# Last layer: slots named by one-hot products and filled by indirect reads; layer 3: masked keys as null keys

**Trace summary.** One profiled execution on the slowest core, in us unless ns is written; L12 is line 12 of the kernel. 1 busy time (PEld: TensorE's weight loads), 2 busy tenths in 40 slices (PEclk: granted clock), 3 DMA queues, 4 the chain that ended last, 5 costly groups with the idle time before them and its releaser, 6 DMA issues.

```text
span 1058.4 us, 16656 instructions
## 1 busy us (share of the span) xinstructions
PE 845.1 (80%) x5174; PEld 670.3 (63%) x5174; DVE 559.8 (53%) x1417; ACT 441.6 (42%) x1053; POOL 400.8 (38%) x395
## 2 busy tenths in 40 slices
PE   5989997999979867499399996599799950089991
PEld 3768875999857644268156665478577740089991
DVE  4078874455438773021568887434488862033334
ACT  3655554666546434136234443222555520044440
POOL 2334442111113437357234344400434445726651
PEclk9899998999999958599679999699799985589996
DMA  9720000000030001142400000000000001112314
GB/s 323 230 80 1 0 1 1 1 0 0 1 149 1 2 5 51 42 142 84 131 1 1 0 0 1 1 1 0 1 1 1 1 0 35 58 62 93 106 54 130
DMA packets 31961, 47.43 MB, mean 45 GB/s; under 512 B 3591, under 2 KB 22363, under 8 KB 31140
## 3 DMA queue, kind: packets, MB, share of 16 engines
q1 hardware_dynamic: 27556, 39.57, 11.5%
q0 software_dynamic: 4352, 7.18, 2.1%
HBM read 29.57 MB, written 18.94 MB: 46 GB/s over the span
## 4 chain that ended last, share of the span: by engine, by line
PE 64%; issue 12%; DVE 11%; POOL 6%; ACT 5%; DMA 3%; ACTq 0%; SPq 0%; POOLq 0%; DVEq 0%
PE PS L582 12%; PE PS L553 9%; PE PS L565 4%; PE PS L852 4%; PE PS L710 3%; PE PS L502 3%; POOL slots L1330 2%; PE PS L789 2%; PE PS L688 2%; POOL SM L1182 2%; PE PS L690 2%; PE PS L689 2%; PE PS L699 2%; PE PS L556 2%; PE PS L842 1%
## 5 line engine op out<-in xcount | busy, mean ns | idle before, releaser
L1245 POOL TENSOR_TENSOR PR<-PR,RI 128x616 f32<-128x616 f32 (+1 forms) x112 | 136.8, 1221 | 262.1 <-DVE RI L1479 262.1
L582 PE MATMUL PS<-VW,PT 128*128 128x128 f32 (+5 forms) x1120 | 155.5, 286 | 18.7 <-ACT PT L987 12.3
L582 PEld LDWEIGHTS PS<-VW,PT 128*128 128x128 f32 (+2 forms) x1120 | 135.4, 193 | 42.9 <-DVE ST L1440 16.1
L1456 DVE TENSOR_REDUCE MX<-PS 128x8 f32<-128x616 f32 (+1 forms) x112 | 89.4, 799 | 96.1 <-PE PS L553 56.4
L985 ACT ACTIVATE PT<-PS 128x512 f32<-128x512 f32 x112 | 66.8, 596 | 164.3 <-PE PS L569 164.3
L553 PE MATMUL PS<-G,XTB 128*128 (+3 forms) x320 | 113.8, 464 | 2.2 <-DVE PR L1467 2.1
L1770 DVE TENSOR_TENSOR HS<-PS,GS 128x384 f32<-128x384 f32 (+2 forms) x80 | 41.8, 530 | 113.4 <-ACT GS L1119 113.4
L1346 POOL DMA_INDIRECT made<-YS,ID x72 | 71.3, 991 | 79.8 <-ACT YS L1130 56.8
L1473 DVE TENSOR_REDUCE RS<-PR 128x8 f32<-128x616 f32 (+1 forms) x112 | 88.8, 792 | 10.3 <-ACT PR L993 6.3
L993 ACT ACTIVATE PR<-PR 128x616 f32<-128x616 f32 (+1 forms) x112 | 81.0, 723 | 26.3 <-DVE PR L1467 19.9
L1330 POOL DMA_INDIRECT slots<-RW,IX x64 | 62.5, 977 | 48.3 <-issue 48.3
(11 more groups left out here) (216 smaller groups left out, 1760.5 us busy)
## 6 DMA issues: line engine op xcount, KB each, us to landing
WS<-in_ew SPq DMA_DIRECT2D x8, 768.0 KB, 4.4
made<-XS SPq DMA_DIRECT2D x2, 2048.0 KB, 17.9
AW<-in_aw SPq DMA_DIRECT2D x2, 2048.0 KB, 7.6
RW<-made SPq DMA_DIRECT2D x16, 256.0 KB, 5.0
WS<-in_ew SPq DMA_DIRECT2D x8, 384.0 KB, 3.3
slots<-XS SPq DMA_DIRECT2D x1, 2580.0 KB, 22.5
XS<-slots SPq DMA_DIRECT2D x8, 322.5 KB, 3.2
slots<-XS SPq DMA_DIRECT2D x1, 2064.0 KB, 14.1
```

The source lines that it names most:

```text
L582: op = mm(acc, PT[0:m, c, :], VW[0:m, batch_of(t), hf * 5 + c, :], start=(hf == 0 and c == 0), stop=end)
L1245: g.tensor_tensor(p, p, RI[:, q, :].unsqueeze(2).to_broadcast([P, 8, KEYS[l]]), ALU.mult).then_inc(prob_ready, 1)
L1456: v.tensor_reduce(mx, scored(q), AX.X, ALU.max).then_inc(max_ready, 1)
```

**Old kernel.**

| | before |
|---|---|
| time, median of 3 runs | 1063.77 us (1062.14 to 1071.71) |
| the profiled execution | 1060.16 us, span 1058.4 us |
| busy: PE, DVE, ACT, POOL | 80%, 53%, 42%, 38% |
| chain that ended last: PE, issue, DVE, POOL | 64%, 12%, 11%, 6% |
| PE idle before L582, ended by the copy PT of L987 | 12.3 us in all, over 1120 matmuls |
| POOL, 32 indirect writes L1330 in layer 4 | 31.2 us busy, 22.5 us idle before them |

**Reference program.**

```python
# layer 3, attention (16 heads, 64 wide)
k, v = jnp.concatenate([nk, k], axis=2), jnp.concatenate([nv, v], axis=2)
sim = jnp.where(full_mask[:, None, None, :], q @ k.T, max_neg)
attn = jax.nn.softmax(sim, axis=-1)
...
# layer 4, feed-forward (E = 8, C = 640)
top_v, top_i = jax.lax.top_k(logits, 2)
pos = jnp.take_along_axis(jnp.cumsum(oh, axis=0) - 1, experts[:, None], axis=1)[:, 0]
kept = pos < C
slot = jnp.where(kept, experts * C + pos, E * C)
buf = jnp.zeros((E * C + 1, D)).at[slot].set(xf[tokens])
gu = jnp.einsum('ecd,efd->ecf', buf[:E * C].reshape(E, C, D), w12)
g, u = jnp.split(gu, 2, axis=-1)
yb = jnp.einsum('ecf,edf->ecd', jax.nn.silu(g) * u, w3).reshape(E * C, D)
ys = yb[jnp.minimum(slot, E * C - 1)] * (weights * kept)[:, None]
out = jnp.zeros((T, D)).at[tokens].add(ys)
```

**Modification.** In layer 4 the scatter, its zeroed table and the loads of slots go. The normalised rows are stored once to DRAM in token order. VectorE builds, for each tile and choice, a one-hot matrix of the place within 128 (LOWS) and a matrix of expert and tile with the token's number in it (PICKS), and 32 matmuls, added up in PSUM, give for each of the 40 slot tiles the token of each slot (SID, GID). GpSimd then fetches each expert's five tiles by indirect reads, two experts ahead, between the writes of outputs. The split of each expert's weights moves from GpSimd to VectorE, in two parts of each expert. In layer 3 the context of a masked key is set to zero and its key to the null key, GpSimd adding the latter to all keys at once; VectorE takes the masked keys' share out of each softmax sum, and the two matmuls of the mask go; the order of one update on VectorE moves. In all layers the copy of the transposed probabilities signals after its first four chunks (pte_ready) and again after the fifth (pte_last), and TensorE waits for each part by itself.

```diff
                     expert_weights(l, k, k)
-                sp.wait_ge(scattered, 16 * 2 * T * (ROUND[l] + 1))
-                for k in range(2):
-                    expert_slots(l, k, k)
+                if l == 1:
+                    sp.wait_ge(scattered, 16 * 2 * T)
+                    for k in range(2):
+                        expert_slots(l, k, k)
+                else:
+                    for b in range(B):
+                        sp.wait_ge(f_xn, T * 3 + (b + 1) * TPB)
+                        sp.dma_start(slots[3].rearrange("(t p) d -> p t d", p=P)[:, b * TPB:(b + 1) * TPB, :],
+                                     RW[:, 0, b * TPB:(b + 1) * TPB, :]).then_inc(x_table, 16)
                         e = e0 + k
-                        if more:
-                            sp.wait_ge(xs_turned, E * ROUND[l] + e + 1)
-                            sp.wait_ge(ids_ready, E * ROUND[l] + e + 1)
+                        if more and l == 1:
+                            sp.wait_ge(xs_turned, e + 1)
+                            sp.wait_ge(ids_ready, e + 1)
                             expert_slots(l, e + 2, k)
...
                                 pe.wait_ge(null_in, 1)
+                                pe.wait_ge(keys_shut, 1)
                         if h == g // 4:
...
                     for a, z in ((0, 512), (512, K8)):
-                        op = mm(flat[:, a:z], lhs[:, par, :], g[:, a:z], start=True, stop=(l != 2))
-                        if l == 2:
-                            mb = MB[:, :, :, :].rearrange("p b h k -> p b (h k)")[:, batch_of(t), a:z]
-                            op = mm(flat[:, a:z], ONEB[:, :], mb, start=False, stop=True)
+                        op = mm(flat[:, a:z], lhs[:, par, :], g[:, a:z], start=True, stop=True)
                     op.then_inc(score_ready, 1)
...
                            start=True, stop=True)
+                    wait(pe, pte_last, u0 + u)
                     x_next()
...
                     for c in range(5):
+                        if c == 4:
+                            pe.wait_ge(pte_last, u0 + u + 1)
                         m = rows_of(l, c)
...
                     mm(PS[:, 1, 0:T * E], ones, m, start=True, stop=True).then_inc(r_sums, 1)
+                if l == 3:
+                    for i in range(NP):
+                        pe.wait_ge(low_ready, i // TPB + 1)
+                        op = mm(PS[:, 2, 0:2 * E * NS], LOWS[:, i, :], PICKS[:, i, :, :, :].rearrange("p r e a -> p (r e a)"),
+                                start=(i == 0), stop=(i == NP - 1))
+                    op.then_inc(placed, 1)
                 if l == 2:
...
                         pe.wait_ge(x3_split, e + 1)
-                        pe.wait_ge(w3_split, e + 1)
+                        pe.wait_ge(w3_split, 2 * e + 2)
                     elif n == 0:
...
                     act.wait_ge(pt_ready, u0 + t * H + hf + 1)
-                    A(PT[:, 0:4, :], PS[:, 4, :].rearrange("p (c n) -> p c n", n=P), ACT.Copy)
+                    A(PT[:, 0:4, :], PS[:, 4, :].rearrange("p (c n) -> p c n", n=P), ACT.Copy).then_inc(pte_ready, 1)
                     m = rows_of(l, 4)
-                    A(PT[0:m, 4, :], PS[0:m, 5, 0:P], ACT.Copy).then_inc(pte_ready, 1)
+                    A(PT[0:m, 4, :], PS[0:m, 5, 0:P], ACT.Copy).then_inc(pte_last, 1)
...
                     g.tensor_copy(KV[:, :, B * NK:B * NK + 1], null_k.unsqueeze(1).to_broadcast([P, 8, 1])).then_inc(null_in, 1)
+                    pool.wait_ge(mask_made, 2)
+                    pool.wait_ge(p_ev, PREP0[2] + CHUNKS[2])
+                    k_all = KV[:, :, 0:B * NK]
+                    g.tensor_tensor(k_all, k_all, OFF[:, :, :].rearrange("p b k -> p (b k)").unsqueeze(1).to_broadcast([P, 8, B * NK]),
+                                    ALU.add).then_inc(keys_shut, 1)
                     pool.wait_ge(null_in, 1)
...
-            def split_expert(e):
+            def gather(e):
                 k = e % 2
-                pool.wait_ge(ws_in[k], 16 * (E // 2 * ROUND[3] + e // 2 + 1))
-                w = WS[:, k, 0:SPLIT3]
-                g.tensor_copy(WH3[:, k, :], w).then_inc(w3_hi, 1)
-                pool.wait_ge(w3_hi, e + 1)
-                g.tensor_tensor(WL3[:, k, 0:SPLIT3], w, WH3[:, k, :], ALU.subtract).then_inc(w3_split, 1)
+                if e >= 2:
+                    pool.wait_ge(xs_turned, E + e - 1)
+                for j in range(NS):
+                    i = e * NS + j
+                    g.indirect_dma_start(XS[:, k, j, :], None, slots[3][0:NTOK, :], bass.IndirectOffsetOnAxis(ap=GID[:, i:i + 1], axis=0),
+                                         bounds_check=NTOK - 1, oob_is_err=False).then_inc(xg_in[k], 16)
+
+            def gather_and_write():
+
+                pool.wait_ge(slots_named, 1)
+                pool.wait_ge(x_table, 16 * B)
+                gather(0)
+                gather(1)
+                for e in range(E):
+                    k = e % 2
+                    if e + 2 < E:
+                        gather(e + 2)
+                    for n, tiles in enumerate(GROUPS[3]):
+                        pool.wait_ge(ys_ready, GROUP0[3] + e * len(GROUPS[3]) + n + 1)
+                        for j in range(tiles):
+                            i = e * NS + sum(GROUPS[3][:n]) + j
+                            g.indirect_dma_start(made[3], bass.IndirectOffsetOnAxis(ap=SID[:, i:i + 1], axis=0),
+                                                 YS[:, output_buffer(3, k, n) + j, :], None,
+                                                 bounds_check=2 * NTOK - 1, oob_is_err=False).then_inc(y_out[k], 16)
                     g.tensor_copy(RW[:, 1, b * TPB:(b + 1) * TPB, 0:D], RW[:, 0, b * TPB:(b + 1) * TPB, 0:D]).then_inc(rows_copied, 1)
-                if l == 3:
-                    pool.wait_ge(e_down, DOWN2 + B)
-                    split_expert(0)
-                pool.wait_ge(slots_clear, 64)
+                pool.wait_ge(slots_clear, 48)
                 pool.wait_ge(r_idx, ROUND[l] + 1)
...
                     k = e % 2
-                    if l == 3 and e < E - 1:
-                        split_expert(e + 1)
                     pool.wait_ge(ids_ready, E * r + e + 1)
...
                     blocks3()
-                if l in (1, 3):
+                if l == 1:
                     scatter(l)
                     write_outputs(l)
+                if l == 3:
+                    gather_and_write()
...
                     dve.wait_ge(sum_ready, u0 + u + 1)
+                    if l == 2:
+                        b = batch_of(t)
+                        v.scalar_tensor_tensor(out=RS[:, q, :], in0=prview(l, ph * H + hf)[:, :, 0], scalar=NOFF[:, at(b, 1)], in1=RS[:, q, :],
+                                               op0=ALU.mult, op1=ALU.add).then_inc(less_ready, 1)
+                        dve.wait_ge(less_ready, u + 1)
                     wait(dve, prob_ready, u0 + u - 1)
...
                         shift(t, ph, hf)
+                        if l == 2 and hf == H - 1 and updating:
+                            end_update(done, before_by(l, ph, lag + 1) % 2)
                         if hf or not first:
                             begin_update(done, before_by(l, ph, lag + 1) % 2)
-                        if hf == H - 1 and updating:
+                        if l != 2 and hf == H - 1 and updating:
                             end_update(done, before_by(l, ph, lag + 1) % 2)
...
             counts = [0]
+
+            def slot_table():
+
+                pos = RK[:, 1, :, :].rearrange("p k t -> p (k t)")
+                chosen = RT[:, 1:3, :, :]
+                dve.wait_ge(cols_made, 2)
+                link(tt(RT[:, 3:5, :, :], chosen, RT[:, 7, :, :].unsqueeze(1).to_broadcast([P, 2, T, E]), ALU.mult))
+                link(v.tensor_reduce(RK[:, 1, :, :], RT[:, 3:5, :, :], AX.X, ALU.add))
+                link(v.scalar_tensor_tensor(out=GE, in0=iota[:, 0, 0:6].unsqueeze(1).to_broadcast([P, NP, 6]), scalar=float(P),
+                                            in1=pos.unsqueeze(2).to_broadcast([P, NP, 6]), op0=ALU.mult, op1=ALU.is_le))
+                link(v.tensor_reduce(PART, GE[:, :, 1:6], AX.X, ALU.add))
+                link(v.scalar_tensor_tensor(out=LOW, in0=PART, scalar=-float(P), in1=pos, op0=ALU.mult, op1=ALU.add))
+                link(tt(SEG, GE[:, :, 0:NS], GE[:, :, 1:NS + 1], ALU.subtract))
+                link(ts(SEGL, SEG, FIRST[:, 0:1], None, ALU.mult))
+                link(tt(SEGH, SEG, COLS[:, 0:NP].unsqueeze(2).to_broadcast([P, NP, NS]), ALU.mult))
+                for r, seg in enumerate((SEGL, SEGH)):
+                    link(tt(PICKS[:, :, r, :, :], chosen.rearrange("p k t e -> p (k t) e").unsqueeze(3).to_broadcast([P, NP, E, NS]),
+                            seg.unsqueeze(2).to_broadcast([P, NP, E, NS]), ALU.mult))
+                for i in range(0, NP, TPB):
```

(97 more changed lines are left out.)

**Forecast.** The prediction took the last layer's bare serial stretch to set the end and VectorE to become layer 3's bound. It summed 26 - 4 + 11 + 4 = 37 us gained, so 1027 us, between 1014 and 1043.

**Outcome.** The edit saved 3.9% of the run time.

| | before | after |
|---|---|---|
| time, median | 1063.9 us (4 runs) | 1021.69 us (4 runs, 1020.28 to 1028.22) |
| ratio, 95% interval | 1 | 0.9607 (0.9572 to 0.9642) |
| span of the profiled execution | 1058.4 us | 1020.3 us |
| busy: PE, DVE, ACT, POOL | 80%, 53%, 42%, 38% | 81%, 58%, 43%, 38% |

A forecast was written before the change was run, and what follows sets the result against it.

The forecast's parts named there:

- 26 us off the path of the last layer: Last layer, before the experts: transposes start near 899 us instead of 925.6, 26 us gained.
- 4 us lost in its experts: Last layer's experts: VectorE takes over the weight splits, about 2.7 us per expert, costing 0.5 us each, 4 us.
- 11 us in layer 3: Layer 3's attention: VectorE becomes the bound, leaving about 0.35 us gained in each of 32 units, 11 us.
- 4 us by the earlier signal: Copied probabilities: the earlier signal cuts into 12.3 us of waits on the second copy, 4 us gained.
- the table was put at 14 us: Last layer's token table: 10.7 us of VectorE element work plus small operations and last matmuls, some 14 us.
- five reads were put at 6.4 us: Last layer, ahead of the first expert: five indirect reads at 1.27 us each take 6.4 us.
- the landing of a read: Last layer, ahead of the first transposes: an indirect read lands in about 2.1 us, as an output write does.
- GpSimd's ten transfers per expert just fit: Last layer's experts: GpSimd issues ten transfers in 12.7 us, fitting 13.6 us per expert as the splits leave it.
- The way in which the change could have lost time: Last layer's experts: reads at 2.54 us make 152 us instead of 109, time 1070 us; chance of slower 0.03.

**Why the prediction was right, and where its terms were off.**

The prediction was 1027 us, a sum of 26 us off the path of the last layer, 4 us lost in its experts, 11 us in layer 3 and 4 us by the earlier signal; 1021.69 us was measured, 0.9607 of the time before (0.9572 to 0.9642). All four mechanisms were at work. The sum came this close partly by luck: the experts lost 2.7 us more than forecast and the signal alone gained 3.0 us more, and the 11 us of layer 3 came about in another way than forecast.

**The main cause is the shorter way to the last layer's first expert.** Before, all 32 indirect writes, 1.27 us each on GpSimd, had to be issued and landed, and then the slots be loaded; after, five indirect reads suffice. From the gate matmuls to the first transposes the stage fell from 58.4 to 33.0 us, 25.4 of the 38.1 us by which the spans differ. With the last layer's part alone this stage took 32.6 us and the kernel 1046.19 us (0.9839 of before). With five more reads asked for ahead of the first expert, the transposes came 6.9 us later. The forecast of 26 us was near because its terms were: the table was put at 14 us and took 13.3; five reads were put at 6.4 us and took 6.8; the landing of a read was put at 2.1 us, as that of an output write, and the transposes began 3.4 us after the last issue; 0.9 us between the table and the first read had no term. In all 24.3 us were needed where the terms add up to 22.5, which would have made it 27 us off the path; the rounding to 26 helped.

The table's price was worked out at 1.3 ns an element, from a reduce over 624 elements; the long operations were cheaper, 3.02 us for two of 1,280 elements and 4.91 us for eight of 512, which is 1.2 ns an element. The Trainium skill, "VectorE: DVE Perf Modes", in the section on the TRN2 errata of operations that read SBUF, has an fp32 tensor_tensor add of N elements at (N + 151) / 0.96 ns; by that an estimate is 1.49 us for 1,280 and 0.69 us for 512. The trace agrees, with 1.49 us for each of the two that make PICKS and 0.69 us for the subtraction of 128x512 in the weight split.

For the landing, "DMA: Bandwidth & Descriptors" of the Trainium skill, in the section on the anatomy of one DMA on the GpSimd path, puts a transfer at about 2.0 us and its bytes over 436 GB/s, an estimate of 2.15 us for a tile of 66 KB. The output writes here agree, with a median of 2.3 us; the first eleven indirect reads do not, with a median of 3.6 us, and the measurement decides.

**The loss in the experts was taken for 4 us and was 6.7.** The cause named was right: VectorE does the weight splits between products that TensorE waits for. An expert took 14.13 us instead of 13.33. With the same splits one and two steps earlier the expert was back at 13.33 us and the stage at 132.4 us, so the loss came not from the amount of work on VectorE but from its place: the second part stood between the last two products of an expert, and the next expert's first matmuls with the weights came 0.6 to 1.0 us later.

**That GpSimd's ten transfers per expert just fit was right.** They were put at 12.7 us by the issue rate. With the splits moved earlier on VectorE, GpSimd took 13.5 us for ten, almost without a wait, while an expert took 13.33 us: nothing was to spare. With the 3.4 us of splits put back on GpSimd an expert took 16.8 us and the kernel 0.9769 of the time before, where the whole change takes 0.9607. The way in which the change could have lost time, an indirect read that holds GpSimd twice as long as a write, did not come about: from issue to issue both take 1.3 us in the median.

**Layer 3: 11 us forecast and 11.2 us measured over its units, but by luck.** The step was that VectorE, with 0.56 us of slack per unit and a new operation of 0.19 us, becomes the bound, so that of the 0.6 us of mask matmuls only about 0.35 are gained in each of 32 units. The mechanism is right: with the null keys in place of the mask's matmuls, and nothing else changed, TensorE waits for VectorE. The size is not. A unit of the steady part gained 0.20 us, from 3.65 to 3.44, because the new operation takes 0.34 us of VectorE's time: it is 0.21 us long, and the next operation waits for its result. At that rate 32 units make 6.5 us. What filled the gap had no term in the forecast: the first six units took 16.3 us instead of 22.0, as TensorE stood at 1.00 of its clock there, where it had worked through the mask's matmuls at 0.50. The whole attention gained 13.5 us in the profile of the full change, 2.3 of them ahead of the first normalising, where before the change the clock stood at 0.50 and the mask's matmuls took 0.87 us a unit.

**The earlier signal was the worst-sized term: 4 us forecast, 7.0 us (4.1 to 9.9) measured alone.** The step that failed was to read the wait from the profile's idle times, 12.3 us in all, and to take a third. In layer 1 the trace shows TensorE as busy, 78.6 of 80 us, yet a unit fell from 3.00 to 2.85 us when the second copy was no longer waited for. Matmuls are shown with modelled ends that overlap the next start, so a wait of 0.17 us between the scores and the products of every second unit is hidden under them. What showed it was the distance from start to start in units of the same kind: 1.26 us between the scores and the products before, 1.09 with the signal alone.

**What stays open.** The three parts alone gained 17.1, 9.5 and 7.0 us, 33.6 in all, and together 41.8; the difference of 8.2 us is no larger than the intervals allow, and whether the parts help one another was not settled. Why the clock of layer 3's first units rose earlier without the mask's matmuls was not tested either.

**What to carry to other kernels.**

Where a scatter must be complete before the first consumer starts, count the transfers that stand ahead of that first consumer, not all of them: inverting the indices and fetching by reads took 27 of 32 transfers off the path here, at 9 us of extra index work on VectorE, even though the number of transfers grew. Work moved to an engine with spare time must be placed where that engine's next product isn't waited for; the same 2.2 us of splits per expert cost 0.8 us or nothing. And before work taken off one engine is counted as gain, look at the slack of the next engine, and price a new small operation there with the wait for its result: here 0.34 us, not 0.21. Where an average over a stage agrees with a forecast, look at its units: 0.35 us per unit was 0.20 in the steady part and the rest a faster start.

**What the runs showed of the hardware.**

The TensorE clock rises at different points in executions of the same stretch of code. In layer 4's attention, views by stretch (us, busy time and instructions of PE, PEld, DVE, ACT and POOL, granted clock, DMA share, GB/s) of the kernel before, and then of the kernel with the earlier signal alone:

```profile
755.00:765.00 10.00, 7.59 (x28) 4.80 (x28) 9.12 (x16) 5.12 (x12) 3.06 (x3) 0.50 0.00 1
765.00:775.00 10.00, 9.59 (x70) 7.59 (x69) 8.02 (x14) 5.18 (x13) 4.23 (x4) 0.95 0.00 0
```

```profile
755.00:765.00 10.00, 7.60 (x31) 3.87 (x29) 7.52 (x12) 5.25 (x11) 2.43 (x2) 0.50 0.00 1
765.00:775.00 10.00, 10.00 (x45) 8.03 (x44) 5.72 (x12) 3.79 (x11) 3.65 (x3) 0.55 0.00 0
```

Both had TensorE busy for 7.6 of the 10 us before, at 0.50 (1.2 GHz); one then ran at 0.95, nearly all of it at 2.4 GHz, the other at 0.55, so at 1.2 GHz for most of 10 us more. These two kernels differ in the signal, but kernels with the same code in this stage spread as well: the full change took 116.4 us, the three runs that start from it 119.1 to 119.4, and before the signal the kernel before took 120.7 and the last layer's part alone 119.4. So the 4.3 us that this stage lost in the profile of the full change are not the change's alone, and a difference of 2 or 3 us is not to be read from one profile. The same holds for the start: GpSimd's first normalising came between 61.1 and 65.8 us over the eight profiled executions.
